# Filter planes, expert weights and first head weights, each issued at an earlier point of the program

## The chip, the cores and the metric

One core of a Trainium2 chip runs the whole program. The metric is the time on the device in microseconds (us), the median of several executions.

## The reference

What has to be computed, in order, on x of shape (2, 128, 128, 64):

```python
x = x + _L0_conv_ref(_ln_c(x), ...)     # head attention over rows, tail attention over columns,
                                        # concat [g, head, tail] -> W1 -> silu -> W2
t = _to_tokens(x)
t = t + _L0_ffn_ref(_ln_t(t), ...)      # first experts
x = _from_tokens(t, x)
x = x + _L1_conv_ref(_ln_c(x), ...)     # gated recurrence in the frequency planes, T = 16
t = _to_tokens(x)
t = t + _L1_ffn_ref(_ln_t(t), ...)      # second experts

# experts: each of 32 experts chooses its 8 best of 16384 tokens
logits = einsum('bsd,ed->bse', x, gate_w) + gate_b
probs = softmax(logits, axis=1)
vals, idx = top_k(probs.transpose(0, 2, 1), 8)
pooled = einsum('bked,bke->bed', gathered, topv)
h = gelu(pooled @ weight1 with bias row); out = h @ weight2 with bias row
outputs.at[..., flat_idx].add(out * topv)

# planes: A_f, B_f = fft2 of 7x7 kernels padded to 128x128
mag = sqrt(Ar ** 2 + Ai ** 2 + 1e-08)
scale = 0.95 * sigmoid(mag) / (mag + 1e-08)
Ar = Ar * scale; Ai = Ai * scale
```

## The kernel before

The 128 rows are worked in NG = 32 groups through software pipelines: the head attention (normalise, project, scores, softmax), then the tail attention, W1, W2 and the logits of the first experts, a group a step, with unrolled steps that fill and drain each pipeline. Between the tail's drain and the second convolution stands a serial stage, experts(0): maxima and indices of the logits, a merge of the two halves of the tokens, a gather of the chosen rows, two layers of expert weights, and a scatter back. The A and B planes of the second convolution are built in that stage too, as 8 row products (dft_rows) and 16 column products (dft_columns) on TensorE with 8 + 16 copies by ScalarE, then magnitudes and scales of A. Each engine executes in program order and waits on semaphores; all direct transfers go through the one queue of SyncE. After the second convolution's drain, experts(1) runs alone and ends the program.

Of the kernel before, what the change touches and what calls it, by code (L numbers as in the profile page):

```python
# [28 lines left out]
ZONE = 19 * 1024 + 512  # L29
# [60 lines left out]
def program(nc, x, Wq_h, Wk_h, Wv_h, Wq_t, Wk_t, Wv_t, W1, b1, W2, b2, gate_w, gate_b, weight1, weight2,  # L90
# [3 lines left out]
    with ExitStack() as ctx:  # L94
# [49 lines left out]
        same_e = sb("same_e", [P, TOP])  # L144

# [44 lines left out]
        zs, hid = (carve(G * P) for _ in range(2))  # L190

# [18 lines left out]
        ew1 = carve(E // 2, HID)  # L210
        eb1 = carve(HID, parts=E)
        ew2 = carve(2, E, C)
        ebias = carve(C, parts=B * E)
# [105 lines left out]
        def by_image(v):  # L319
# [5 lines left out]
        V_FFN = ("top", "nmax", "top_at", "at", "low_v", "low_i", "esum", "peak", "low_s", "best", "best_at", "pos", "pick",  # L325
                 "picked", "index", "row", "nbest", "row_at0", "row_at1", "scaled", "total", "inverse", "topv", "diag", "weight0", "weight1",
# [36 lines left out]
        def _(sp):  # L363
# [14 lines left out]
            late_at = -(-LATE // 7)  # L378

# [235 lines left out]
        def _(pe):  # L615
# [17 lines left out]
            pe.wait_ge(s["w_sb"], 2)  # L633
            def transposes(st, k, t):
# [5 lines left out]
                if t or st.on(k - 1):  # L640
                    pe.wait_ge(s["yT"], g)
                for i in range(G):
# [113 lines left out]
            def tail(st):  # L756
# [30 lines left out]
            def dft_rows(k):  # L787
                i = k // (CHUNKS // 4)
                if k >= 2:
                    pe.wait_ge(s["dft_sb"], k - 1)  # L790
                for j in range(2):
                    c = (2 * k + j) % (CHUNKS // 2) * CHUNK
                    mm = nc.tensor.matmul(bank[:, k % 2, j * N:(j + 1) * N], taps[i][:, c:c + CHUNK, :].rearrange("p c q -> p (c q)"),
                                          basis, start=True, stop=True)
                mm.then_inc(s["dft_ps"], 1)

            def dft_columns(n):
                pe.wait_ge(s["dft_sb"], n // 2 + 1)
                if n >= 2:
                    pe.wait_ge(s["plane_sb"], n - 1)  # L800
                for r in range(2):
                    for t in range(2):
                        q = slice(t * 2 * SLOT, (t + 1) * 2 * SLOT)
                        to = bank[:, 2 + 2 * (n % 2) + t, :].rearrange("p (c r v) -> p r c v", c=2, r=2)[:, r]
                        mm = nc.tensor.matmul(to, half_dft[n // 2 % 2][q, n % 2, :], dft[q, r, t * 2 * N:(t + 1) * 2 * N],
                                              start=True, stop=True)
                mm.then_inc(s["plane_ps"], 1)

            def experts(f):
                if f == 0:  # L810

                    pe.wait_ge(s["taps"], 2)
                    pe.wait_ge(s["logits"], NG)
                    pe.wait_ge(s["rows_new"], NG)
                    dft_rows(0)
                    for k in range(CHUNKS // 4):
                        dft_rows(k + 1)
                        dft_columns(2 * k)
                        dft_columns(2 * k + 1)
                for op, src in (("row", row_f), ("topv", topv)):  # L820
# [5 lines left out]
                    if f == 0 and op == "row":  # L826
                        dft_columns(CHUNKS // 2)
                        dft_columns(CHUNKS // 2 + 1)
                        dft_rows(CHUNKS // 4 + 1)
                pe.wait_ge(s["ffn_v"], FFN_V * f + ffn_v("diag"))  # L830
                if f == 0:
                    pe.wait_ge(s["dft_sb"], CHUNKS // 4 + 2)
                nc.tensor.matmul(psV[upto, :], ones[upto, upto], diag.rearrange("p k q -> p (k q)"), start=True, stop=True)\
                    .then_inc(s["ffn_t"], 1)
                if f == 0:
                    dft_columns(CHUNKS // 2 + 2)
                    dft_columns(CHUNKS // 2 + 3)
                    dft_rows(CHUNKS // 4 + 2)
# [11 lines left out]
                nc.tensor.matmul(hidden, select[:, :], eb1, start=True, stop=False)  # L850
                for i in range(4):
                    for j in range(4):
                        mm = nc.tensor.matmul(psP[0][j * 32:(j + 1) * 32, 0:HID], pooledZ[:, j, i * 32:(i + 1) * 32],
                                              ew1[:, 4 * j + i, :], start=False, stop=i == 3)
# [7 lines left out]
                for h in range(2):  # L862
                    for j in range(4):
                        mm = nc.tensor.matmul(psP[0][j * 32:(j + 1) * 32, :], ehT[:, h, j * 32:(j + 1) * 32],
                                              ew2[:, h, TOP * j:TOP * (j + 1), :].rearrange("p e c -> p (e c)"),
# [9 lines left out]
                if f == 0:  # L875
                    dft_columns(CHUNKS - 4)
                    dft_rows(CHUNKS // 2 - 1)
                    for n in range(CHUNKS - 3, CHUNKS):
                        dft_columns(n)

# [80 lines left out]
        def _(act):  # L961
# [88 lines left out]
            def head(st):  # L1050
                if st.on(-2):
                    keep(st, -2)
                if st.on(1):
                    copy_xT(st, 1, 0)
                if st.on(2):
# [11 lines left out]
                if st.on(4):  # L1067
                    mean(st, 4, 0, INPUT)

            def tail(st):  # L1070
# [27 lines left out]
                if st.on(-1):  # L1098
# [7 lines left out]
                    nc.scalar.activation(psD, zs, ACT.Tanh, scale=0.5).then_inc(s["tanh"], 1)  # L1106

# [7 lines left out]
            nc.scalar.activation(masked[:, :], ident[:, :], ACT.Identity, scale=MASKED).then_inc(s["masks"], 1)  # L1115
            act.wait_ge(s["w_ps"], 1)
# [16 lines left out]

            def half_copy(k):
                act.wait_ge(s["dft_ps"], k + 1)
                if k >= 2:
                    act.wait_ge(s["plane_ps"], 2 * k - 2)
                nc.scalar.activation(half_dft[k % 2].rearrange("p j v -> p (j v)"), bank[:, k % 2, 0:2 * N],
                                     ACT.Identity).then_inc(s["dft_sb"], 1)

            def plane_copy(n):
                i, c = n // (CHUNKS // 2), n % (CHUNKS // 2) * CHUNK
                act.wait_ge(s["plane_ps"], n + 1)
                nc.scalar.activation(quad[:, 2 * i:2 * i + 2, :, c:c + CHUNK],
# [586 lines left out]
```

## Time and profile before

| | |
|---|---|
| time, median of 3 runs | 1185.06 us (1184.89 to 1186.25) |
| the profiled execution: its own time | 1183.34 us |
| its span | 1181.6 us |
| TensorE matmul busy | 946.3 us (80%) |
| VectorE busy | 896.4 us (76%) |
| ScalarE busy | 841.8 us (71%) |
| GpSimd busy | 735.3 us (62%) |
| loads of expert weights | 4 of 1024 KB, 10.0 us to landing; 8 of 512 KB, 9.6 us |

Busy time is the union of an engine's instructions; the span is the profiled execution from first to last instruction. In the rows of the timeline the columns are start (us from the span's start), duration, engine and line, operation, what it writes and reads, number of instructions merged, and in brackets the idle time before it with what ended it. DVE is VectorE, ACT ScalarE, POOL GpSimd, PE TensorE.

### The profile page before, as it was taken

The numbers are of one execution on the slowest core, as the hardware profiler recorded it, in microseconds if no ns is written. First come the engines' busy times: TensorE is split into PE (matmuls) and PEld (weight loads), VectorE is DVE, ScalarE is ACT, GpSimd is POOL, SyncE is SP. The second block draws the span as 40 slices with busy tenths as digits, with TensorE's granted clock in tenths as the row PEclk, the third lists the DMA queues.
The fourth block names the chain that finished last, engine by engine and source line by source line (L and its number), as shares of the span: only waits on it lengthen the run. The fifth ranks groups of instructions, "written<-read, shape, count | busy, mean of one in ns | idle before, by whom it ended". The sixth has DMA issues, their size and how long they took to land.

```text
span 1181.6 us, 23339 instructions
## 1 busy us (share of the span) xinstructions
PE 946.3 (80%) x6485; PEld 664.6 (56%) x6485; DVE 896.4 (76%) x1438; ACT 841.8 (71%) x1572; POOL 735.3 (62%) x803
## 2 busy tenths in 40 slices
PE   4999999979999999975556788888888878887423
PEld 3677677656777777754324555556655556555201
DVE  2777777648888888865666888887888887888654
ACT  3777777756777777754875788887788887888320
POOL 4556556416888888872117788886788887887111
PEclk9999999999999999985656899987899997999655
DMA  4433333214443434324602222222222222221280
GB/s 96 87 81 71 80 79 71 63 37 94 90 103 80 106 80 104 75 63 82 76 8 51 44 63 55 53 53 53 45 62 54 53 53 53 53 44 37 59 116 6
DMA packets 297633, 77.82 MB, mean 66 GB/s; under 512 B 292682, under 2 KB 297208, under 8 KB 297592
## 3 DMA queue, kind: packets, MB, share of 16 engines
q1 hardware_dynamic: 296360, 76.68, 31.2%
q0 software_dynamic: 512, 0.53, 0.2%
q8 instruction: 19, 0.31, 0.1%
q14 instruction: 22, 0.18, 0.1%
q10 hardware_dynamic: 720, 0.12, 0.1%
HBM read 51.85 MB, written 25.43 MB: 65 GB/s over the span
## 4 chain that ended last, share of the span: by engine, by line
DVE 18%; issue 11%; ACT 8%; PE 7%; POOL 3%; DMA 2%; DVEq 1%; ACTq 0%; POOLq 0%; SPq 0%
DVE bank L1581 4%; DVE bank L1584 3%; DVE zone L1584 3%; PE bank L894 3%; PE bank L903 1%; DVE zone L1581 1%; DVE zone L1402 1%; ACT logits L1149 1%; POOL zone L587 1%; DVE zone L1662 1%; DVE bank L1652 1%; ACT zone L1271 1%; ACT zone L1328 1%; DMA x_d<-zone 1%; DVE zone L1471 1%
## 5 line engine op out<-in xcount | busy, mean ns | idle before, releaser
L517 POOL TENSOR_TENSOR zone<-zone 128x1024 f32<-128x1024 f32 x64 | 121.4, 1896 | 150.0 <-DVE zone L1411 150.0
L903 PE MATMUL bank<-zone,ident 128*128 128x256 f32 x384 | 114.7, 410 | 24.9 <-DVE zone L1581 16.6
L894 PE MATMUL bank<-Wgblk,zone 128*128 128x128 f32 x768 | 127.4, 316 | 0.0
L894 PEld LDWEIGHTS bank<-Wgblk,zone 128*128 128x128 f32 x768 | 107.5, 217 | 25.4 <-issue 25.4
L1581 DVE TENSOR_TENSOR bank<-zone,bank 128x256 f32<-128x256 f32 (+1 forms) x224 | 112.4, 502 | 9.0
L509 POOL TENSOR_TENSOR zone<-zone 128x512 f32<-128x512 f32 x96 | 103.3, 1076 | 24.0 <-ACT zone L989 14.7
L501 POOL TENSOR_TENSOR zone<-zone 128x512 f32<-128x512 f32 x96 | 101.7, 1059 | 24.7 <-ACT zone L971 15.3
L903 PEld LDWEIGHTS bank<-zone,ident 128*128 128x128 f32 x384 | 72.2, 201 | 57.2 <-DVE zone L1581 36.2
L1379 DVE TENSOR_REDUCE zone<-bank 128x8 f32<-128x1024 f32 x64 | 78.1, 1220 | 34.5 <-PE bank L712 34.5
L1409 DVE TENSOR_REDUCE zone<-zone 128x8 f32<-128x1024 f32 x64 | 77.9, 1217 | 28.2 <-ACT zone L1034 28.2
L1581 DVE TENSOR_TENSOR zone<-zone,bank 128x512 f32<-128x512 f32 (+1 forms) x128 | 76.9, 616 | 18.8 <-PE bank L903 16.5
L587 POOL TENSOR_TENSOR zone<-quad,zone 128x256 f32<-128x256 f32 x128 | 90.9, 735 | 0.0
L737 PEld LDWEIGHTS bank<-zone 128*64 128x64 f32 x1024 | 55.4, 138 | 61.8 <-ACT zone L1041 38.8
L576 POOL TENSOR_TENSOR zone<-quad,zone 128x256 f32<-128x256 f32 x128 | 88.8, 719 | 0.0
L1384 DVE TENSOR_TENSOR zone<-bank,zone 128x1024 f32<-128x1024 f32 x64 | 78.4, 1225 | 5.7 <-DVE zone L1379 2.5
L737 PE MATMUL bank<-zone 128*64 128x128 f32 x1024 | 70.9, 281 | 12.7 <-ACT zone L1041 12.7
L1402 DVE TENSOR_REDUCE zone<-zone 128x8 f32<-128x512 f32 x96 | 65.0, 677 | 20.1 <-ACT zone L979 15.9
L909 PE MATMUL bank<-ident,zone 128*128 128x128 f32 x256 | 42.4, 291 | 46.5 <-DVE zone L1656 42.2
L712 PEld LDWEIGHTS bank<-zone 64*128 64x128 f32 x1024 | 63.8, 192 | 27.8 <-issue 27.8
L1029 ACT ACTIVATE zone<-bank 128x512 f32<-128x512 f32 x64 | 38.3, 598 | 57.6 <-PE bank L689 57.5
L1041 ACT ACTIVATE zone<-bank 128x1024 f32<-128x1024 f32 x64 | 65.5, 1023 | 19.0 <-PE bank L722 17.9
L1395 DVE TENSOR_REDUCE zone<-zone 128x8 f32<-128x512 f32 x96 | 65.4, 681 | 15.6 <-DMA zone<-in_x 8.3
(223 smaller groups left out, 2544.7 us busy)
## 6 DMA issues: line engine op xcount, KB each, us to landing
zone<-in_x SPq DMA_DIRECT2D x128, 128.0 KB, 2.4
zone<-x_d SPq DMA_DIRECT2D x128, 128.0 KB, 2.4
xn_d<-zone SPq DMA_DIRECT2D x64, 128.0 KB, 2.0
zone<-xn_d SPq DMA_DIRECT2D x64, 128.0 KB, 2.4
x_d<-zone SPq DMA_DIRECT2D x64, 128.0 KB, 2.1
out<-zone SPq DMA_DIRECT2D x64, 128.0 KB, 2.1
zone<-in_L_ffn_weight SPq DMA_DIRECT2D x4, 1024.0 KB, 10.0
zone<-in_L_ffn_weight SPq DMA_DIRECT2D x8, 512.0 KB, 9.6
```

The lines of the kernel that those rows point to most:

```text
L501: nc.gpsimd.tensor_tensor(flat(r.dst[m]), flat(r.src[m]), across(r.stats[m][:, 1, :]), ALU.subtract)\
L509: nc.gpsimd.tensor_tensor(flat(r.dst[m]), flat(r.dst[m]), across(r.stats[m][:, 4, :]), ALU.mult)\
L517: nc.gpsimd.tensor_tensor(prob[m], prob[m], den[m][:, 1, :].unsqueeze(2).broadcast_to([P, K, P]), ALU.mult)\
L576: nc.gpsimd.tensor_tensor(half(m_[:, i, :]), plane(p, st), u[:, :, :, h], ALU.mult)\
L587: nc.gpsimd.tensor_tensor(half(n_[:, i, :]), plane(p, st, 1), xr[:, :, :, h], ALU.mult)\
L737: mm = nc.tensor.matmul((psA if t else psO[m])[b * C:(b + 1) * C, q * P:(q + 1) * P], val[m][:, q, b, :], probT[:, b * HALF + q, :], start ...
L894: mm = nc.tensor.matmul(sigma[:, t, i * P:(i + 1) * P], xT[m][:, i * P:(i + 1) * P], Wgblk[:, t, :], start=False, stop=i == G - 1)
L903: mm = nc.tensor.matmul(mixed[:, o * K * CH:(o + 1) * K * CH], w[:, :], products[:, i, :], start=sign == 0, stop=sign == 1)
L1379: nc.vector.tensor_reduce(peak, all_scores, AX_X, ALU.max).then_inc(s["peak"], 1)
L1384: nc.vector.tensor_tensor(prob[m], all_scores, peak.unsqueeze(2).broadcast_to([P, K, P]), ALU.subtract)\
L1409: nc.vector.tensor_reduce(den[m][:, 0, :], prob[m], AX_X, ALU.add).then_inc(s["den"], 1)
L1581: did(V.tensor_tensor(out, a, b, op))
```

## The change

Four things are moved. (1) The first four dft_rows with their copies, and six of the columns, stand in the last four steps of the tail pipeline; the rest stand at the head of experts(0), ahead of everything else there. (2) Expert weights get places of their own and are loaded at steps 2, 4 and 6 of the tail (first experts; the second half of weight2 after the logits) and at the last step of the second convolution (second experts). (3) In both experts stages the merge of candidates comes ahead of the exponential sums, which go behind the row numbers; the sum of A's squares goes ahead of the shares (L1512 of before), and the scaled planes partly move from the convolution's first steps to the end of experts(0). (4) At the program's start the reciprocal root of the first group and the head's weights stand ahead of the tail's weights.

```diff
         mixer = carve(TOP, B * E, parts=B * E)
+        assert taken[0] <= attention_end, taken[0]
+        taken[0] = attention_end
         half_dft = [carve(2, N) for _ in range(2)]
+        first_half = carve(E, C)
         assert taken[0] <= PLANE_ZONE, taken[0]
-        spare = Bim[:, :, :].rearrange("p v c -> p (v c)")[:, 0:TOK // 8].bitcast(BF16)
+        ew1 = (zone[:, PLANE_ZONE:].rearrange("p (a h) -> p a h", h=HID),
+               Bre[:, :, :].rearrange("p v c -> p (v c)").rearrange("p (a h) -> p a h", h=HID))
+        whole = Bim[:, :, :].rearrange("p v c -> p (v c)").rearrange("p (h e c) -> p h e c", h=2, e=E)
+        ew2 = ((first_half, second_half), (whole[:, 0], whole[:, 1]))
...
-        V_FFN = ("top", "nmax", "top_at", "at", "low_v", "low_i", "esum", "peak", "low_s", "best", "best_at", "pos", "pick",
-                 "picked", "index", "row", "nbest", "row_at0", "row_at1", "scaled", "total", "inverse", "topv", "diag", "weight0", "weight1",
+        V_FFN = ("top", "nmax", "top_at", "at", "low_v", "low_i", "best", "best_at", "pos", "pick",
+                 "picked", "index", "row", "nbest", "row_at0", "row_at1", "esum", "peak", "low_s", "scaled", "total", "inverse", "topv", "diag", "weight0", "weight1",
                  "sum", "mean", "centred", "ssq", "weight", "weighted", "pooled", "mixer0") + tuple(
                      f"{k}{i}" for i in range(1, TOP) for k in ("same", "mixer")) + ("emask", "efold", "eout", "new")
         A_FFN = ("exp0", "exp1", "ebest", "emax", "sq", "lnv", "rstd", "pooledT", "gelu", "turned")
...
             late_at = -(-LATE // 7)
+
+            def first_weights(f):
+                for q in range(2):
+                    sp.dma_start(ew1[f][q * C:(q + 1) * C, :, :], weight1[f][q::2, 0:C, :].rearrange("e d h -> d e h"))\
+                        .then_inc(s["ew_in"], 16)
+                sp.dma_start(eb1[:, :], weight1[f][:, C, :]).then_inc(s["ew_in"], 16)
+
+            def second_weights(f, h):
+                for q in range(2):
+                    o = h * P + q * P // 2
+                    sp.dma_start(ew2[f][h][q * P // 2:(q + 1) * P // 2, :, :],
+                                 weight2[f][:, o:o + P // 2, :].rearrange("e p o -> p e o")).then_inc(s["ew2_in"], 16)
+
+            def second_bias(f):
+                for b in range(B):
...
                     load(st, 3, 1, by_column(xn_d))
                 if st.on(-1):
                     load_again(st, -1, 1, by_column(x))
+                if st.turn is None and st.n == 2:
+                    first_weights(0)
+                if st.turn is None and st.n == 4:
+                    second_weights(0, 0)
+                if st.turn is None and st.n == 6:
+                    second_bias(0)
...
-                for i in range(2):
-                    sp.wait_ge(s_rst[i], 32 * (NG // 2) * (f + 1))
-                sp.wait_ge(s["logits"], NG * (f + 1))
-                for q in range(2):
-                    sp.dma_start(ew1[q * C:(q + 1) * C, :, :], weight1[f][q::2, 0:C, :].rearrange("e d h -> d e h"))\
-                        .then_inc(s["ew_in"], 16)
-                sp.dma_start(eb1, weight1[f][:, C, :]).then_inc(s["ew_in"], 16)
+                if f == 0:
+                    sp.wait_ge(s["logits"], NG)
+                    second_weights(0, 1)
                 sp.wait_ge(s["ffn_v"], FFN_V * f + ffn_v("low_i"))
...
-                for h in range(2):
-                    for q in range(2):
-                        o = h * P + q * P // 2
-                        sp.dma_start(ew2[q * P // 2:(q + 1) * P // 2, h, :, :],
-                                     weight2[f][:, o:o + P // 2, :].rearrange("e p o -> p e o")).then_inc(s["ew2_in"], 16)
-                for b in range(B):
-                    sp.dma_start(ebias[b * E:(b + 1) * E, :], weight2[f][:, HID, :]).then_inc(s["ew2_in"], 16)
...
+                if st.turn is None and st.n == NG - 1:
+                    sp.wait_ge(s["ahead_did"], ahead_did(st, "n4"))
+                    first_weights(1)
+                    for h in range(2):
+                        second_weights(1, h)
+                    second_bias(1)
...
             pe.wait_ge(s["w_sb"], 1)
             for b in range(B):
                 q = slice(b * C, (b + 1) * C)
+                nc.tensor.matmul(psS[0][q, 0:C], wraw[:, 1, :], wraw[:, 0, :], start=True, stop=True)
+                nc.tensor.matmul(psP[0][q, 0:C], wraw[:, 2, :], w1T[:, 1, :], start=True, stop=True)
+                mm = nc.tensor.matmul(psV[q, 0:C], ident[0:C, 0:C], w1T[:, 0, :], start=True, stop=True)
+            mm.then_inc(s["w_ps"], 1)
+            for b in range(B):
+                q = slice(b * C, (b + 1) * C)
+                nc.tensor.matmul(psS[1][q, 0:C], wraw[:, 4, :], wraw[:, 3, :], start=True, stop=True)
+                nc.tensor.matmul(psP[1][q, 0:C], wraw[:, 5, :], w1T[:, 2, :], start=True, stop=True)
                 for i in range(2):
-                    nc.tensor.matmul(psS[i][q, 0:C], wraw[:, 3 * i + 1, :], wraw[:, 3 * i, :], start=True, stop=True)
-                    nc.tensor.matmul(psP[i][q, 0:C], wraw[:, 3 * i + 2, :], w1T[:, 1 + i, :], start=True, stop=True)
                     nc.tensor.matmul(psD[q, i * E:(i + 1) * E], (ident, centred)[i][0:C, 0:C], gwT[:, i, :], start=True, stop=True)
-                nc.tensor.matmul(psV[q, 0:C], ident[0:C, 0:C], w1T[:, 0, :], start=True, stop=True)
                 mm = nc.tensor.matmul(psA[q, 0:C], w2raw[:, :], ident[0:C, 0:C], start=True, stop=True)
...
+            def dft_rows(k):
+                i, to = k // (CHUNKS // 4), 6 if k < CHUNKS // 4 else k % 2
+                if k == 0:
+                    pe.wait_ge(s["taps"], 2)
+                    pe.wait_ge(s["z"], NG)
+                elif k < CHUNKS // 4:
+                    pe.wait_ge(s["dft_sb"], k)
+                elif k < CHUNKS // 4 + 2:
+                    pe.wait_ge(s["logits"], NG)
+                    pe.wait_ge(s["rows_new"], NG)
+                else:
+                    pe.wait_ge(s["dft_sb"], k - 1)
+                for j in range(2):
+                    c = (2 * k + j) % (CHUNKS // 2) * CHUNK
+                    mm = nc.tensor.matmul(bank[:, to, j * N:(j + 1) * N], taps[i][:, c:c + CHUNK, :].rearrange("p c q -> p (c q)"),
+                                          basis, start=True, stop=True)
...
+            def dft_columns(n):
+                pe.wait_ge(s["dft_sb"], n // 2 + 1)
+                if n >= 2:
+                    pe.wait_ge(s["plane_sb"], n - 1)
+                else:
+                    pe.wait_ge(s["sub"], 2 * NG)
+                    pe.wait_ge(s["pT"], 2 * NG)
...
+                if st.turn is None and st.n == -1 and t == 0:
+                    pe.wait_ge(s["w_sb"], 3)
...
                     transposes(st, 2, 1)
+                if st.turn is None and st.n > NG:
+                    k = st.n - NG - 1
+                    dft_rows(k)
+                    if k:
+                        dft_columns(2 * k - 2)
+                        dft_columns(2 * k - 1)
...
-                if st.on(1):
+                if st.on(1) and not (st.turn is None and st.n == -1):
                     copy_xT(st, 1, 0)
-                if st.on(2):
+                if st.on(2) and not (st.turn is None and st.n == -2):
...
+                if st.turn is None and st.n == NG:
+                    for i in range(2):
+                        v = taps[i][SECOND:SECOND + KS, :, KS:2 * KS]
+                        nc.scalar.activation(v, v, ACT.Identity, scale=-1.0).then_inc(s["taps"], 1)
+                if st.turn is None and st.n > NG:
+                    k = st.n - NG - 1
+                    half_copy(k)
+                    if k:
+                        plane_copy(2 * k - 2)
+                        plane_copy(2 * k - 1)
...
             act.wait_ge(s["w_ps"], 1)
...
                 q = slice(b * C, (b + 1) * C)
+                nc.scalar.activation(Gblk[0][q, q], psS[0][q, 0:C], ACT.Identity, scale=float(C) ** -0.5)
+                nc.scalar.activation(Vblk[0][q, q], psP[0][q, 0:C], ACT.Identity)
+                last = nc.scalar.activation(W1blk[q, q], psV[q, 0:C], ACT.Identity)
+            last.then_inc(s["w_sb"], 1)
+            copy_xT(Step(-1), 1, 0)
+            act.wait_ge(s["w_ps"], 3)
+            for b in range(B):
+                q = slice(b * C, (b + 1) * C)
+                nc.scalar.activation(Gblk[1][q, q], psS[1][q, 0:C], ACT.Identity, scale=float(C) ** -0.5)
+                nc.scalar.activation(Vblk[1][q, q], psP[1][q, 0:C], ACT.Identity)
                 for i in range(2):
-                    nc.scalar.activation(Gblk[i][q, q], psS[i][q, 0:C], ACT.Identity, scale=float(C) ** -0.5)
-                    nc.scalar.activation(Vblk[i][q, q], psP[i][q, 0:C], ACT.Identity)
                     nc.scalar.activation(gate_blk[i][q, b * E:(b + 1) * E], psD[q, i * E:(i + 1) * E], ACT.Identity)
-                nc.scalar.activation(W1blk[q, q], psV[q, 0:C], ACT.Identity)
                 last = nc.scalar.activation(W2blk[q, q], psA[q, 0:C], ACT.Identity, scale=0.5)
             last.then_inc(s["w_sb"], 1)
             attention(act, head, tail, -4, 28, NG + 5, begun=2)
             act.preload_act_table_set("natural_log_exp_and_others")
...
-                        nc.scalar.activation(v, v, ACT.Identity, scale=-1.0).then_inc(s["taps"], 1)
-                    half_copy(0)
-                    for k in range(CHUNKS // 4):
-                        half_copy(k + 1)
-                        plane_copy(2 * k)
-                        plane_copy(2 * k + 1)
+                    for k in range(CHUNKS // 4, CHUNKS // 2 + 1):
+                        if k < CHUNKS // 2:
+                            half_copy(k)
+                        plane_copy(2 * k - 2)
+                        plane_copy(2 * k - 1)
                     exps_summed()
                     act.wait_ge(s["plane_sb"], CHUNKS // 2)
...
                 if f == 0:
-                    plane_copy(CHUNKS // 2)
-                    half_copy(CHUNKS // 4 + 1)
-                    for n in range(CHUNKS // 2 + 1, CHUNKS // 2 + 4):
-                        plane_copy(n)
-                    half_copy(CHUNKS // 4 + 2)
+                    act.wait_ge(s["plane_v"], plane_v("sum"))
+                    magnitude("ln0", part(p2, 0), part(p1, 0), ACT.Ln, bias=1e-8)
                 done("centred")
                 nc.scalar.activation(esq, erow, ACT.Square).then_inc(s["ffn_a"], 1)
                 done("ssq")
                 nc.scalar.activation(erstd, esumr, ACT.Ln, bias=EPS_T, scale=1.0 / C).then_inc(s["ffn_a"], 1)
                 act.wait_ge(s["ffn_a"], FFN_A * f + ffn_a("lnv"))
                 nc.scalar.activation(erstd, erstd, ACT.Exp, scale=-0.5).then_inc(s["ffn_a"], 1)
-                if f == 0:
-                    act.wait_ge(s["plane_v"], plane_v("sum"))
-                    magnitude("ln0", part(p2, 0), part(p1, 0), ACT.Ln, bias=1e-8)
                 fed("pooledT")
                 act.wait_ge(s["ffn_p"], f + 1)
...
-                if st.turn is None and st.n == -3:
-                    plane_copy(CHUNKS - 4)
-                    half_copy(CHUNKS // 2 - 1)
-                    plane_copy(CHUNKS - 3)
-                    squared_scale(0)
-                if st.turn is None and st.n == -2:
-                    squared_scale(1)
...
                 did(V.tensor_copy(i16[:, 0:TOP], pack[upto, 0:TOP]))
                 if f == 0:
                     bias_parts()
-                told("exp1")
-                did(V.tensor_reduce(pack[:, TOP + 1:TOP + 2], esum, AX_X, ALU.add))
-                did(V.tensor_copy(pack[:, TOP:TOP + 1], top[:, 0:1]))
-                after("peak")
-                did(V.tensor_copy(sums2[:, 0, :], pack[upto, TOP:TOP + 2]))
-
                 dve.wait_ge(s["merged"], 32 * (f + 1))
-                after("low_s")
+                after("low_i")
                 did(V.max(best, v16))
                 after("best")
...
+                told("exp1")
+                did(V.tensor_reduce(pack[:, TOP + 1:TOP + 2], esum, AX_X, ALU.add))
+                did(V.tensor_copy(pack[:, TOP:TOP + 1], top[:, 0:1]))
+                after("peak")
+                did(V.tensor_copy(sums2[:, 0, :], pack[upto, TOP:TOP + 2]))
+                if f == 0:
+                    magnitudes()
                 told("emax")
...
                     did(V.tensor_copy(weight[h, :], psA[h, TOP:2 * TOP][:, part]))
-                if f == 0:
-                    magnitudes()
...
+                    scaled_planes(0)
+                    squared_plane(0)
             experts(0)
...
-                if st.turn is None and st.n in (-3, -1):
-                    scaled_planes((st.n + 3) // 2)
+                if st.turn is None and st.n == -3:
+                    scaled_planes(1)
                 if st.turn is None and st.n == -2:
-                    squared_plane(0)
+                    squared_plane(1)
                 if st.on():
                     squared("r0 too")
                     stt(V4, d2, -2.0, power, ALU.mult, ALU.add)
```

## Rows read from the trace of the kernel before

**Rows 1.** The timeline, first 34 us: GpSimd's scaling of the first group.
```profile
17.39 1.04 POOL L509 TENSOR_TENSOR zone<-zone 128x512 f32<-128x512 f32 x1 [8.18 <-ACT zone L989]
```

**Rows 2.** The timeline, last step of the tail's drain and experts(0).
```profile
543.93 1.12 PE L656 MATMUL bank<-ident,zone 128*128 128x128 f32 x4 [1.90 <-POOL zone L509]
...
552.12 3.79 PE L805 MATMUL bank<-Amag,zone 64*128 64x256 f32 x16
...
572.19 7.12 ACT L1149 ACTIVATE logits<-quad 128x4096 f32<-128x4096 f32 x2
...
581.51 4.42 DVE L1356 TENSOR_TENSOR logits<-logits 128x4096 f32<-128x4096 f32 x1
...
586.91 0.42 DVE L1529 TENSOR_REDUCE zone<-zone 128x4 f32<-128x256 f32 x1 [0.97 <-DMA zone<-x_d,zone]
```

**Rows 3.** The chain of waits, last 92 us (start, duration, what).
```profile
1143.64 6.10 DMA zone<-out,zone
...
1174.73 2.20 DMA out<-zone
```

More of the change, by code:

```diff
@@ L28 @@
 TINY = 1e-30
-ZONE = 19 * 1024 + 512
+ZONE = 19 * 1024 + 256
 EARLY, LATE = 15, 39
@@ L144, in program @@
         same_e = sb("same_e", [P, TOP])
+        eb1 = sb("eb1", [E, HID])
+        ebias = sb("ebias", [B * E, C])
         quad = sb("quad", [P, 4, N, CH])
@@ L190, in program @@
         zs, hid = (carve(G * P) for _ in range(2))
+        attention_end = taken[0]
         taken[0] = rows_end
@@ L209, in program @@
         taken[0] = 0
[L210 to L213, printed above, removed]
+        second_half = carve(E, C)
+        taken[0] = rows_end - TOK // 8
+        spare = carve(TOK // 8).bitcast(BF16)
         top = carve(TOP)
@@ L378, in _ @@
             late_at = -(-LATE // 7)
+            def first_weights(f):
[10 more added lines that the diff above has]
+                for b in range(B):
+                    sp.dma_start(ebias[b * E:(b + 1) * E, :], weight2[f][:, HID, :]).then_inc(s["ew2_in"], 16)
             def by_row(v):
@@ L631, in _ @@
                 mm = nc.tensor.matmul(psA[q, 0:C], w2raw[:, :], ident[0:C, 0:C], start=True, stop=True)
             mm.then_inc(s["w_ps"], 1)
-            pe.wait_ge(s["w_sb"], 2)
+            def dft_rows(k):
[14 more added lines that the diff above has]
+                                          basis, start=True, stop=True)
+                mm.then_inc(s["dft_ps"], 1)
@@ new lines, in dft_columns @@
+            def dft_columns(n):
[5 more added lines that the diff above has]
+                    pe.wait_ge(s["pT"], 2 * NG)
+                for r in range(2):
+                    for t in range(2):
+                        q = slice(t * 2 * SLOT, (t + 1) * 2 * SLOT)
+                        to = bank[:, 2 + 2 * (n % 2) + t, :].rearrange("p (c r v) -> p r c v", c=2, r=2)[:, r]
+                        mm = nc.tensor.matmul(to, half_dft[n // 2 % 2][q, n % 2, :], dft[q, r, t * 2 * N:(t + 1) * 2 * N],
+                                              start=True, stop=True)
+                mm.then_inc(s["plane_ps"], 1)
@@ L641, in transposes @@
                     pe.wait_ge(s["yT"], g)
+                else:
+                    pe.wait_ge(s["w_sb"], 1)
                 for i in range(G):
@@ L783, in tail @@
                     transposes(st, 2, 1)
-            attention(pe, head, tail, -2, 28, NG + 5)
[L787 to L807, printed above, removed]
+                if st.turn is None and st.n > NG:
[4 more added lines that the diff above has]
+                        dft_columns(2 * k - 1)
+            attention(pe, head, tail, -2, 28, NG + 5)
             def experts(f):
                 if f == 0:
[L812 to L815, printed above, removed]
-                    for k in range(CHUNKS // 4):
-                        dft_rows(k + 1)
-                        dft_columns(2 * k)
-                        dft_columns(2 * k + 1)
+                    for k in range(CHUNKS // 4, CHUNKS // 2 + 1):
+                        if k < CHUNKS // 2:
+                            dft_rows(k)
+                        dft_columns(2 * k - 2)
+                        dft_columns(2 * k - 1)
+                    pe.wait_ge(s["plane_sb"], CHUNKS)
                 for op, src in (("row", row_f), ("topv", topv)):
@@ L849, in experts @@
                 hidden = psP[0][:, 0:HID]
-                nc.tensor.matmul(hidden, select[:, :], eb1, start=True, stop=False)
+                nc.tensor.matmul(hidden, select[:, :], eb1[:, :], start=True, stop=False)
                 for i in range(4):
@@ L853, in experts @@
                         mm = nc.tensor.matmul(psP[0][j * 32:(j + 1) * 32, 0:HID], pooledZ[:, j, i * 32:(i + 1) * 32],
-                                              ew1[:, 4 * j + i, :], start=False, stop=i == 3)
+                                              ew1[f][:, 4 * j + i, :], start=False, stop=i == 3)
                 mm.then_inc(s["ffn_t"], 1)
@@ L864, in experts @@
                         mm = nc.tensor.matmul(psP[0][j * 32:(j + 1) * 32, :], ehT[:, h, j * 32:(j + 1) * 32],
-                                              ew2[:, h, TOP * j:TOP * (j + 1), :].rearrange("p e c -> p (e c)"),
+                                              ew2[f][h][:, TOP * j:TOP * (j + 1), :].rearrange("p e c -> p (e c)"),
                                               start=h == 0, stop=h == 1)
@@ L874, in experts @@
                 mm.then_inc(s["ffn_t"], 1)
[L875 to L879, printed above, removed]
             experts(0)
@@ L1068, in head, with half_copy, plane_copy @@
                     mean(st, 4, 0, INPUT)
+            def half_copy(k):
+                act.wait_ge(s["dft_ps"], k + 1)
+                if k >= 2:
+                    act.wait_ge(s["plane_ps"], 2 * k - 2)
+                nc.scalar.activation(half_dft[k % 2].rearrange("p j v -> p (j v)"), bank[:, 6 if k < CHUNKS // 4 else k % 2, 0:2 * N],
+                                     ACT.Identity).then_inc(s["dft_sb"], 1)
+            def plane_copy(n):
+                i, c = n // (CHUNKS // 2), n % (CHUNKS // 2) * CHUNK
+                act.wait_ge(s["plane_ps"], n + 1)
+                nc.scalar.activation(quad[:, 2 * i:2 * i + 2, :, c:c + CHUNK],
+                                     bank[:, 2 + 2 * (n % 2):4 + 2 * (n % 2), :].rearrange("p t (c r v) -> p r v (t c)", c=2, r=2),
+                                     ACT.Identity).then_inc(s["plane_sb"], 1)
             def tail(st):
@@ L1115, in _ @@
             nc.scalar.activation(masked[:, :], ident[:, :], ACT.Identity, scale=MASKED).then_inc(s["masks"], 1)
+            rstd(Step(-2), 2, 0, INPUT)
             act.wait_ge(s["w_ps"], 1)
@@ L1169, in experts @@
                     nc.scalar.activation(bgrow[:, 2, :], bgrow[:, 2, :], ACT.Identity, scale=-1.0).then_inc(s["masks"], 1)
-                    for i in range(2):
-                        v = taps[i][SECOND:SECOND + KS, :, KS:2 * KS]
-                        nc.scalar.activation(v, v, ACT.Identity, scale=-1.0).then_inc(s["taps"], 1)
-                    half_copy(0)
-                    for k in range(CHUNKS // 4):
-                        half_copy(k + 1)
-                        plane_copy(2 * k)
-                        plane_copy(2 * k + 1)
+                    for k in range(CHUNKS // 4, CHUNKS // 2 + 1):
+                        if k < CHUNKS // 2:
+                            half_copy(k)
+                        plane_copy(2 * k - 2)
+                        plane_copy(2 * k - 1)
                     exps_summed()
@@ L1233, in experts @@
                         magnitude(f"inv{h}", part(p2, h), part(p2, h), ACT.Exp, scale=-1.0)
-            def squared_scale(h):
-                act.wait_ge(s["plane_v"], plane_v(f"scale{h}"))
-                magnitude(f"square{h}", part(p3, h), part(p2, h), ACT.Square)
+                    for h in range(2):
+                        act.wait_ge(s["plane_v"], plane_v(f"scale{h}"))
+                        magnitude(f"square{h}", part(p3, h), part(p2, h), ACT.Square)
             experts(0)
@@ L1318, in conv1 @@
                     did(A.activation(aside, tr[m], ACT.Identity))
-                if st.turn is None and st.n == -3:
-                    plane_copy(CHUNKS - 2)
-                    plane_copy(CHUNKS - 1)
                 if st.on(3):
@@ L1512, in experts @@
                 did(V.tensor_tensor(ratio[:, 0:2], emax[:, 0:2], sums2[:, :, 1], ALU.mult))
-                after("scaled")
+                after("low_s", "scaled")
                 did(V.tensor_reduce(ratio[:, 2:3], ratio[:, 0:2], AX_X, ALU.add))
@@ L1525, in experts @@
                     did(V.tensor_copy(weight[h, :], psA[h, TOP:2 * TOP][:, part]))
-                if f == 0:
-                    magnitudes()
                 dve.wait_ge(s["gathered"], 16 * LANES * (f + 1))
@@ L1558, in experts @@
                 dve.wait_ge(s["ew2_in"], 16 * SECOND_LOADS * (f + 1))
-                did(V.tensor_tensor(eout, psA[upto, 0:C], ebias, ALU.add))
+                did(V.tensor_tensor(eout, psA[upto, 0:C], ebias[:, :], ALU.add))
                 dve.wait_ge(s["ffn_t"], FFN_T * f + ffn_t("mix"))
@@ L1665, in conv1 @@
                     square_sums(st, 3, 2, INPUT)
-                if st.turn is None and st.n == -1:
-                    squared_plane(1)
             pipeline(dve, conv1, -3, 2, 28, NG + 2)
```

21 lines of the change are left out of this document (removed).

## The prediction

> The two attention pipelines and the second convolution keep their work, so only the serial pieces move: the start, the tail's drain, the two experts stages and the convolution's first steps.
>
> End of the program: the last gather lands 6.10 us after its issue, with four megabytes of weights in flight; a scatter alone takes 2.20 us [rows 3]. With the weights loaded earlier I take 3.9 us off, and 0.4 us for the exponential sums that leave the merge: 4.3 us, all on the final chain.
>
> Start: GpSimd waited 8.18 us, until 17.39, for a reciprocal root that stood behind all weight copies [rows 1]. It can run 5 us sooner, but the first keys still wait for all the weights; I count 3 us, carried through the filled pipeline.
>
> Drain: TensorE had 1.90 us free before the last step's transposes, but two of the steps ahead of the last now hold a pair of columns each, 3.79 us on the first pass of before [rows 2], plus rows and the ScalarE copies behind them. I add 2.5 us (0.5 if the clock stays up, 5 if not).
>
> Experts(0): the gather starts some 2.5 us sooner and is free of the weights, but that buys nothing. About six column pairs remain after the last logits; exponentials, the squares (7.12 us) and the sum of squares (4.42 us), now ahead of the shares, run one after another. From these I get the rows' mean at the same distance behind the logits as at 586.91 [rows 2]: 0. The scaled planes only fill 5 us of VectorE's idle time and delay the first group's statistics by 2 us, while ScalarE's copies vanish: 0.7 us off. The 2 MB loaded in the tail's second step may stall a step: 0.4 us added.
>
> Sum: -4.3 - 3 + 2.5 - 0.7 + 0.4 = -5.1 us, from 1185.06 to 1180.0 us.
>
> The strongest way to the other side: the drain's in-order queues stretch each of its last steps by 3 us and the early weight loads stall several tail steps, eating the start's gain: 1188 us.
>
> I predict 1180.0 us, with 1173.5 to 1185.0 as the range; faster by over 0.2% 0.72, within 0.2% 0.19, slower 0.09.

## The result and the profile after

The changed kernel ran in 1182.42 us (median of 20 runs), the kernel before in 1186.68 us (median of 20). The ratio is 0.9933, with a 95% interval of 0.9906 to 0.9961: the change took 0.67% off, between 0.4 and 0.9%, or 8 us (4.6 to 11.1) of 1185. The ratio leaves out executions that were disturbed, the four slowest of the kernel after (1193.2 to 1195.7 us) among them; over all 20 runs each, the medians are 4.3 us apart and the means (1189.29 and 1183.06 us) 6.2 us. The profiled execution took 1173.89 us, the third shortest of its 20, with a span of 1172.1 us, 9.5 us under the 1181.6 us of before.

The timeline of the kernel after, with the lines that answer to [rows 1] and [rows 2], and the serial places between them (start, duration, engine and line, operation, output and inputs, count, idle time before):

```profile
11.67 1.04 POOL L534 TENSOR_TENSOR zone<-zone 128x512 f32<-128x512 f32 x1 [2.46 <-ACT zone L1021]
...
17.45 2.05 PE L745 MATMUL bank<-zone,Gblk 128*128 128x512 f32 x2 [1.89 <-ACT W2blk L1193]
...
535.38 3.62 PE L692 MATMUL bank<-Amag,zone 64*128 64x256 f32 x15
...
541.75 1.89 PE L692 MATMUL bank<-Amag,zone 64*128 64x256 f32 x15
...
543.64 0.66 PE L720 MATMUL bank<-ident,zone 128*128 128x128 f32 x4
...
546.82 8.69 DVE L1500 MAX8 zone<-logits 128x8 f32<-128x8192 f32 x1 [11.47 <-ACT logits L1046]
...
571.89 1.18 POOL L581 DMA_INDIRECT zone<-x_d,zone  x1 [24.45 <-DVE zone L1532]
...
572.00 7.12 ACT L1199 ACTIVATE logits<-quad 128x4096 f32<-128x4096 f32 x2
...
579.16 4.42 DVE L1385 TENSOR_TENSOR logits<-logits 128x4096 f32<-128x4096 f32 x1 [6.79 <-ACT logits L1199]
...
585.36 0.42 DVE L1557 TENSOR_REDUCE zone<-zone 128x4 f32<-128x256 f32 x1
```

Two lines of the kernel before to set beside them, its first keys and its first gather's issue:

```profile
20.87 2.08 PE L679 MATMUL bank<-zone,Gblk 128*128 128x512 f32 x2 [1.21 <-ACT zone L1000]
...
575.65 1.18 POOL L556 DMA_INDIRECT zone<-x_d,zone  x1 [27.34 <-DVE zone L1509]
```

GpSimd's scaling of the first group stands at 11.67 us instead of 17.39 [rows 1]; the first keys (the first product with Gblk) are at 17.45 us, where before had them at 20.87. In the drain the two column pairs (L692) stand between the logits' steps, the first at 3.62 us and the second at 1.89 us. The rows' mean (L1557) comes at 585.36 us instead of 586.91 [rows 2], and what it waited for is no longer a transfer: VectorE came to it straight from the shares and weights, behind the squares and their sum.

The chain of waits of the kernel after, last part (start, duration, what):

```profile
1137.67 2.35 DMA zone<-out,zone
...
1165.32 2.18 DMA out<-zone
```

The last gather lands 2.35 us behind its issue, against 6.10 [rows 3]; the scatter is as before, 2.18 against 2.20.

To compare kernels, the span is cut at six events that all of them have. "Second group" is the second time that the convolution's product for the next group starts (L1662 of before, L1692 of after), "maxima" the first instruction over all logits in each experts stage, "mean" the first sum over gathered rows. The parts are differences of starts read from the timelines, in us; the kernels in the last four columns are those of the experiments.

| part | before | after | start and end alone | middle alone | planes behind the drain | scaled planes in the convolution |
|---|---|---|---|---|---|---|
| to the first keys | 20.87 | 17.45 | 17.45 | 20.86 | 17.45 | 17.45 |
| keys to first maxima | 526.83 | 529.37 | 526.83 | 528.22 | 525.54 | 528.73 |
| first maxima to mean | 39.21 | 38.54 | 38.28 | 37.05 | 47.08 | 38.55 |
| mean to second group | 74.90 | 74.84 | 74.57 | 76.46 | 74.01 | 75.47 |
| second group to second maxima | 454.60 | 450.25 | 458.75 | 459.19 | 469.58 | 455.26 |
| second maxima to mean | 33.36 | 29.60 | 29.83 | 32.56 | 29.59 | 29.76 |
| mean to the end | 31.83 | 32.05 | 32.09 | 32.06 | 32.05 | 32.08 |
| span | 1181.6 | 1172.1 | 1177.8 | 1186.4 | 1195.3 | 1177.3 |
| span without the fifth part | 727.0 | 721.85 | 719.05 | 727.21 | 725.72 | 722.04 |

The fifth part runs the same instructions in all six kernels, but for the placement of the planes' last pieces in front of it and the weight loads at its end, and yet lies between 450.25 and 469.58 us. A view by stretches shows why (length, busy time and count of each engine, granted clock of TensorE as a share of 2.4 GHz, DMA share, GB/s). The kernel after, its step from the second to the third group, and two neighbouring steps later on (PE, PE loads, DVE, ACT, POOL in this order):

```profile
660.20:673.04 12.84, 11.22 (x61) 7.72 (x61) 11.98 (x26) 10.08 (x20) 10.59 (x16) 1.00 0.28 61
...
784.50:798.50 14.00, 11.07 (x61) 7.72 (x61) 12.27 (x27) 12.27 (x26) 11.22 (x16) 1.00 0.26 56
798.53:815.82 17.29, 15.33 (x61) 11.10 (x61) 12.40 (x27) 12.88 (x27) 11.24 (x16) 0.70 0.21 46
```

In the later two, the 61 matmul records take 11.07 us at a clock of 1.00 and 15.33 us at a mean clock of 0.70, that is with part of the stretch at 1.2 GHz; VectorE's work stays at 12.3 us, and the group is 3.3 us longer. Of the 30 steps from the second group to the last, 4 were 16.9 us or longer before, 3 after, and 6, 6, 9 and 4 in the four experiments. So of the 9.5 us between the two profiled executions, 454.60 - 450.25 = 4.35 us lie in a part that varies by more than that, and 727.0 - 721.85 = 5.15 us lie elsewhere.

The timed runs bear this out, for each has a mean granted clock on record. A straight line through the runs of each kernel, with one slope for all six (9.1 us less for each 0.01 of mean clock), leaves 1.6 us of scatter, where the times of one kernel spread over about 20 us. At a mean clock of 0.905 these lines give the following times, an estimate with about 1 us of uncertainty each (for before, from its 31 runs on the chip of the experiments):

| | before | after | start and end alone | middle alone | planes behind the drain | scaled planes in the convolution |
|---|---|---|---|---|---|---|
| time at mean clock 0.905, us | 1183.4 | 1181.7 | 1177.4 | 1186.8 | 1184.2 | 1181.9 |
| less that of after | 1.7 | 0 | -4.3 | 5.1 | 2.5 | 0.2 |
| spans without the fifth part, less that of after | 5.15 | 0 | -2.80 | 5.36 | 3.87 | 0.19 |

Among the five changed kernels the two rows agree within 1.5 us. Before stands apart, as part of its low clock lies where it costs little: its last part has a mean clock of 0.57 and takes 31.8 us, that of after 0.66 and 32.05 us. At the same mean, before's convolution had the higher clock, so its line says too little of the gain.

### The profile page after: what moved, and what is told of

Its sections match the earlier page's. It is cut to its first block, busy times and chain, and to the rows that moved or that the text cites. A ratio compares the mean times of both kernels' runs of the same rounds, so it can differ in the third digit from the quotient of the medians.

```text
span 1172.1 us, 23344 instructions
## 1 busy us (share of the span) xinstructions
PE 929.4 (79%) x6485; PEld 654.9 (56%) x6485; DVE 895.3 (76%) x1438; ACT 842.9 (72%) x1572; POOL 732.4 (62%) x803
## 4 chain that ended last, share of the span: by engine, by line
DVE 19%; issue 12%; ACT 8%; PE 6%; POOL 2%; DMA 2%; DVEq 1%; ACTq 0%; POOLq 0%; SPq 0%
DVE bank L1611 4%; DVE bank L1614 3%; PE bank L926 3%; DVE zone L1614 3%; PE bank L935 1%; DVE zone L1611 1%; DVE zone L1431 1%; DMA x_d<-zone 1%; ACT logits L1199 1%; DVE zone L1692 1%; ACT zone L1310 1%; ACT zone L1357 1%; PE bank L923 1%; DVE bank L1682 1%; DVE zone L1500 1%
## 5 line engine op out<-in xcount | busy, mean ns | idle before, releaser
L803 PE MATMUL bank<-zone 128*64 128x128 f32 x1024 | 70.9, 281 | 12.7 <-ACT zone L1073 12.7
L1431 DVE TENSOR_REDUCE zone<-zone 128x8 f32<-128x512 f32 x96 | 65.1, 678 | 19.3 <-ACT zone L1011 15.2
L941 PEld LDWEIGHTS bank<-ident,zone 128*128 128x128 f32 x256 | 30.5, 145 | 85.0 <-ACT zone L1032 37.7
```

The source lines that it names most:

```text
L803: mm = nc.tensor.matmul((psA if t else psO[m])[b * C:(b + 1) * C, q * P:(q + 1) * P], val[m][:, q, b, :], probT[:, b * HALF + q, :], start ...
```

## The experiments

The theory: the kernel's serial pieces are separate, and the gain is that of the start (3.4 us) and of the last gather (3.75 us), while drain, first experts and planes about cancel. The rival: the difference comes from the clock in the second convolution, or from the middle part. All four kernels ran on one chip; the kernel before took 1184.94 us there (median of 31 runs).

### Start and end alone

The kernel of before, with these two parts of the change, the places in memory that the early weights need, and nothing else:

```diff
+            rstd(Step(-2), 2, 0, INPUT)
             act.wait_ge(s["w_ps"], 1)
...
+            last.then_inc(s["w_sb"], 1)
+            copy_xT(Step(-1), 1, 0)
+            act.wait_ge(s["w_ps"], 3)
...
+                if st.turn is None and st.n == NG - 1:
+                    sp.wait_ge(s["ahead_did"], ahead_did(st, "n4"))
+                    first_weights(1)
+                    for h in range(2):
+                        second_weights(1, h)
+                    second_bias(1)
```

> The kernel of before with two parts of the change alone: the first head's weights and the first group's reciprocal root first, and the second experts' weights loaded in the last step of the second convolution. Theory of separate serial pieces: the first keys move from 20.87 to about 17.4 us, the last gather lands about 2.35 us behind its issue instead of 6.10, and nothing between moves, so the span falls by 3.1 + 3.75 = 6.9 us, to about 1174.7 us at equal clock; the time to about 1178. Rival, the clock: the 9.5 us between the two profiled executions come from fewer groups of the second convolution in which TensorE's granted clock was low; then this kernel is within 2 us of before where its slow groups are as many as before's.

Measured: 1180.19 us (median of 10), ratio 0.9954 (0.9902 to 1.0006); span 1177.8 us. Its chain of waits at the last gather:

```profile
1143.17 2.52 DMA zone<-out,zone
```

The first keys are at 17.45 us, and from them to the first maxima it takes 526.83 us, to the hundredth what before takes: the 3.42 us of the start arrive behind 500 us of pipeline. The hundredth is luck. Up to the logits of the last full step, 495.34 us behind the keys in before and 495.66 here, the two differ by 0.3 us, and four kernels that have the same code from the keys to there took 494.04 to 495.63 us. The last gather lands in 2.52 us, and the part that holds it is 3.53 us shorter. Outside the fifth part the kernel is 7.95 us below before, the 3.42 and 3.53 us and 1.0 us of small differences; the fifth part is 4.15 us longer, with 6 long steps against 4. The rival fails: with more slow groups than before the span is still 3.8 us shorter. The timing agrees in size but does not exclude zero by itself. This is also the shortest of the six kernels outside the fifth part, 719.05 us against the 721.85 of after, and at equal mean clock (the table above): the rest of the change, added to these two, costs 2.8 us there.

### Middle alone

The kernel after with just those two parts undone (all head and tail weights first; the second experts' weights loaded in their own stage):

```diff
-                if st.turn is None and st.n == NG - 1:
-                    sp.wait_ge(s["ahead_did"], ahead_did(st, "n4"))
-                    first_weights(1)
...
+                else:
+                    sp.wait_ge(s["logits"], 2 * NG)
+                    first_weights(1)
...
-            rstd(Step(-2), 2, 0, INPUT)
```

> The kernel after with those two parts undone: all weights first at the start, the second experts' weights loaded in their own stage; the drain, the first experts and the planes stay as after. Theory of separate pieces: the drain's 2.2 us are paid back by 0.65 us up to the rows' mean, 0.85 us up to the last sum before the scatter, and 1.5 us from there to the third group of the convolution, so the span is 0.8 us (0 to 2) below before, about 1180.8 us at equal clock. The last gather starts a little sooner against the weights' loads than before and should land 4 to 6 us behind its issue. Rival, the clock and TensorE's fuller drain: most of the 9.5 us is in this middle part, and the span is 3 to 6 us below before.

Measured: 1189.33 us (median of 10), ratio 0.9978 (0.9923 to 1.0033); span 1186.4 us. The chain at the last gather, and the step from the second to the third group by stretches:

```profile
1149.00 5.31 DMA zone<-out,zone
```

```profile
662.59:679.63 17.04, 15.34 (x61) 11.11 (x61) 12.06 (x26) 11.19 (x22) 11.26 (x16) 0.70 0.21 46
```

Outside the fifth part it takes 727.21 us, 0.2 us above before, where 0.8 us less was expected, and no gain of the middle part can be seen. The two halves of the change do not quite add up: -7.95 and +0.2 make -7.7 us, and together they measure -5.15. Part of the 2.6 us between is the drain, where the first column pair took 2.62 us in this kernel and 3.62 in the kernel after (below). The gather, again beside the weights' loads, takes 5.31 us to land. The last row also settles a doubt: the kernel after has the same code in this step and took 12.84 us for it at a clock of 1.00, so the short step there was the clock's and not the placement's.

### Planes behind the drain

The kernel after, without rows and columns in the last steps of the tail:

```diff
-                if st.turn is None and st.n > NG:
-                    k = st.n - NG - 1
-                    dft_rows(k)
...
-                    for k in range(CHUNKS // 4, CHUNKS // 2 + 1):
+                    for k in range(CHUNKS // 2 + 1):
                         if k < CHUNKS // 2:
                             dft_rows(k)
```

> The kernel after, with the rows and columns of the planes taken out of the tail's drain: all 8 row products and 16 column products stand at the head of the first experts. If the drain hides them at a price: the last logits come 2.2 us sooner than in the kernel after, but ScalarE has three more half copies and eight... in sum about 8.3 us more work between the last logits and the exponential sums (from 17.5 to about 26 us), so the rows' mean comes about 6.1 us later than after, and the span rises by about 6 us, to 1178 us. Rival: ScalarE's work there was hidden behind the maxima and indices, and the drain placement only costs: the span falls by 2.2 us, to about 1170 us.

Measured: 1184.98 us (median of 12), ratio 0.9977 (0.9929 to 1.0024); span 1195.3 us, with 9 long steps. Its timeline, the first maxima and the first exponentials:

```profile
542.99 8.69 DVE L1485 MAX8 zone<-logits 128x8 f32<-128x8192 f32 x1 [10.07 <-ACT logits L1037]
...
569.00 3.71 ACT L1193 ACTIVATE zone<-logits,zone 128x4096 bf16<-128x4096 f32 x1
```

The maxima come 3.83 us sooner than after. Of this, 1.6 us are there before any plane is touched (the logits of the last full step, 494.04 against 495.63 us behind the keys, with the same code), and 2.2 us are the drain's own price: from those logits to the last ones it took 30.71 us here and 32.93 after. Stretches of single steps show where, first the kernel after, its step with the first column pair and the next one, then the same step of this kernel (length, busy time and count of PE, PE loads, DVE, ACT, POOL, clock, DMA share, GB/s):

```profile
534.53:541.32 6.79, 6.10 (x29) 4.78 (x30) 0.69 (x1) 3.70 (x7) 2.65 (x3) 0.62 0.00 0
541.32:546.01 4.69, 3.68 (x29) 2.65 (x30) 0.00 (x0) 3.44 (x5) 2.10 (x2) 1.00 0.01 3
```

```profile
532.10:537.37 5.27, 2.23 (x8) 1.01 (x8) 0.69 (x1) 1.37 (x4) 3.12 (x3) 0.50 0.00 0
```

The step with the first pair is 1.5 us longer, a step two before it 1.1 us (5.06 against 3.98 us, at a mean clock of 0.75 against 1.00), and the step with the second pair, at a clock of 1.00, is no longer than here without one (4.69 against 4.83 us).

The exponentials start 26.0 us behind the maxima against 17.5, and the rows' mean comes 4.7 us later than after (6.1 were expected). So ScalarE's copies there are not hidden: each stands in front of the exponentials. The drain placement is worth about 4 us against the same planes behind it (725.72 against 721.85 us outside the fifth part). That is no gain against before, which had only the A planes there and most B planes in later places; what they cost there was not measured by itself.

### Scaled planes in the convolution

The kernel after with one piece moved back:

```diff
                     scales()
-                    scaled_planes(0)
-                    squared_plane(0)
...
-                if st.turn is None and st.n == -3:
-                    scaled_planes(1)
+                if st.turn is None and st.n in (-3, -1):
+                    scaled_planes((st.n + 3) // 2)
```

> The kernel after, with the scaled planes and the squared plane of the first half put back into the convolution's first steps. Theory one, VectorE's long two-input operations hold up GpSimd, which issues the scatters: the four scatters take 10.0 us from the first issue to the end as before, instead of 12.7, and the convolution's second and third groups come about 4 us later against its first loads, net about 1.4 us slower than after (0 to 3), span about 1173.5 us. Rival, the scatters were long for another reason (their data, the queue): they stay at 12.7 us, and the kernel is about 4 us slower than after, span about 1176 us.

Measured: 1175.28 us (median of 10), ratio 0.9873 (0.9822 to 0.9923); span 1177.3 us. The timelines, GpSimd's last two scatters with VectorE's work beside them, first of the kernel after:

```profile
610.20 4.49 DVE L1390 SCALAR_TENSOR_TENSOR logits<-zone,logits 128x2048 f32<-128x2048 f32 x2 [4.21 <-ACT logits L1199]
611.18 2.15 POOL L585 DMA_INDIRECT x_d<-zone  x1 [1.47 <-DMA x_d<-zone]
...
614.61 4.49 DVE L1396 TENSOR_TENSOR quad<-quad,logits 128x2048 f32<-128x2048 f32 x2
...
614.81 2.92 POOL L585 DMA_INDIRECT x_d<-zone  x1 [1.48 <-DMA x_d<-zone]
618.96 1.48 SPq L425 DMA_DIRECT2D zone<-x_d  x3
```

and of this experiment:

```profile
610.68 2.21 POOL L585 DMA_INDIRECT x_d<-zone  x1 [1.47 <-DMA x_d<-zone]
...
614.37 0.97 POOL L585 DMA_INDIRECT x_d<-zone  x1 [1.48 <-DMA x_d<-zone]
616.56 7.57 SPq L425 DMA_DIRECT2D zone<-x_d  x6
```

With the scaled planes away the last scatter's issue takes 0.97 us instead of 2.92, and the loads behind it start 10.8 us after the first scatter's issue instead of 12.7 (before: 10.0). The third issue stays long, beside the scales (L1390), which were not moved. The convolution's first two groups then lose more than the scatters gained: from the rows' mean to the second group it takes 75.47 us against 74.84. (That the second group's product starts at 660.20 us in both kernels is a coincidence, as the mean came 0.6 us sooner here.) The sign is that of the forecast net loss of 1.4 us, the size less than half of it, and outside the fifth part the two kernels are 0.2 us apart: the placement is neutral within what a trace can tell. The low ratio is the clock's: the ten runs have a mean clock of 0.912, the twenty of after 0.904, and at equal clock the two kernels are 0.2 us apart. Why these ten had the higher clock is open.

## Why the prediction was right, and where it was not

**The size and the cause.** The forecast was 1180.0 us from 1185.06, 5.1 us less. Measured was a ratio of 0.9933 (0.9906 to 0.9961), about 8 us, with the medians 4.3 us apart, and 5.15 us between the two traces outside the convolution's steady part (from its second group to the maxima of the second experts, whose length follows the granted clock: 450.25 us in one trace, 469.58 in another, with nearly the same code). The main cause is the two places where nothing else runs beside the chain. At the start, the first keys moved from 20.87 to 17.45 us. At the end, the last gather landed in 2.35 us instead of 6.10 since the weights were already in. With these two alone in the kernel of before, the span outside the steady part fell by 7.95 us, of which 3.42 and 3.53 us in these two places; with everything else of the change but not these two, it rose by 0.2 us. That the sum came so close, 5.1 and 5.15, is in part luck: its terms missed by up to 0.7 us each, in both directions.

**Start: 3 us said, 3.4 measured.** The step was that GpSimd's first scaling could run 5 us sooner (it ran 5.7 us sooner) but that the keys still waited for all weights. They did: the kernel after shows 1.89 us of idle before the keys, ended by ScalarE's last weight copy. That the pipeline behind would carry it was an assumption; the runs bear it out within the 1.6 us by which the same code varies there, with 526.83 us from keys to maxima with the start part and without it.

**End: 4.3 us said, 3.8 measured.** The part on the gather was right in size, 3.9 said and 3.75 measured. Its reading of the row was not: not four megabytes but two were in flight, the second-layer weights (4 loads of 512 KB), issued from 1136.30 us on; the first-layer weights had been issued at 1116.39 us, 27 us before the last gather, and such loads took 10 us to land. The other part, 0.4 us for the sums that leave the merge, was wrong: from the maxima to the first gather's issue it took 23.36 us before and 23.36 us after. The three small VectorE instructions had run while the two merge transfers were issued and landed (1134.46 to 1136.80 us in the trace before), so they were not on the chain.

**Drain: 2.5 us added, 2.5 measured in the profiled pair.** From first keys to maxima the three kernels with planes in the drain took 529.37, 528.22 and 528.73 us, the three without 526.83, 526.83 and 525.54: 2.4 us more in the mean. With the planes taken out of the drain alone, the drain itself (last full step to last logits) fell from 32.93 to 30.71 us, 2.2 us. The mechanism was TensorE's order and its clock: the first column pair took 3.62 us of the drain at a granted clock of 0.50 (1.2 GHz), and its step 1.5 us more than without it. TensorE was busy throughout these 4 us, the next pair took 1.89 us at a clock of 1.00 (2.4 GHz), and its step took no longer than without it. Where the first pair took only 2.62 us, its step was 0.9 us shorter. The Trainium skill, "TensorE: Matmul & The Clock Gate", section "What's actually happening", says that the throttled state is the default and that activity releases it; the drain's two column pairs agree with that.

**First experts: 0 said, 0.7 us less measured.** The step said that an earlier gather buys nothing, since six column pairs, exponentials, squares and their sum follow one another. In the kernel after the gather is issued at 571.89 us instead of 575.65, and the rows' mean comes only 0.67 us closer to the maxima. With all planes put behind the drain, that distance grew from 38.5 to 47.1 us, which shows that ScalarE's copies carry it.

**From the experts to the convolution: 0.7 us less said, 0.1 us less measured, and the mechanism was half missed.** The step took VectorE's idle time of 5 us before the first load as free. It was idle, but GpSimd was not: it was issuing scatters, and the scaled planes stretched one issue from 0.97 to 2.92 us. What the convolution's first groups then saved was of the same size. With the scaled planes back in the convolution, the way from the rows' mean to the second group's product took 75.47 us against 74.84, and that issue 0.97 us again.

**Early weights: 0.4 us added, nothing to be seen.** The stretch from the keys to the last full step's logits was 495.63 us with the 2 MB loaded in the tail's second step and 495.66 us in the kernel with only start and end changed. Three more kernels with the early load took 494.04 to 495.42 us, so 0.4 us could not have been told apart.

**The way to the other side** was a drain stretched by 3 us a step and stalled tail steps. Only one column pair ran at the low clock throughout, its step was 1.5 us longer, and no tail step stalled.

**What stays open.** The two traces explain 5.15 us outside the steady part. The timed 8 us may hold some more, which the interval (4.6 to 11.1) allows; the runs follow their mean granted clock so closely (9 us for each 0.01) that a somewhat higher clock in the runs of the kernel after would be enough for it. Whether the change itself alters how often the clock falls in the convolution was not settled: the number of long steps went from 3 to 9 between kernels whose code there is nearly the same. Whether the middle part of the change should stay was not asked, but the runs bear on it: with start and end alone the kernel was 2.8 us shorter outside the steady part than with the whole change, and an estimated 4.3 us shorter at equal mean clock.

## What to carry to other kernels

Look first for the places where one chain runs alone: here each microsecond of a late transfer or of a badly ordered first step was close to a microsecond of the total, and a pipeline of 500 us passed it on. Work moved into a "free" stretch has to be free for every engine that it touches: ask which queue it stands in front of, and whether the engine next to it is issuing the very transfers that end the stretch. Before a small difference between two traces is explained, cut them at common events and see whether the stretch that differs runs the same code at the same granted clock. And measure a change's parts each alone: here two of them did the work, and the rest took some of it back.

## What was not expected of the hardware

- GpSimd's issue of an indirect scatter took 0.97 to 1.00 us alone, 2.92 us beside VectorE's product of two tensors in the on-chip memory (128x2048 each), and 1.35 to 2.28 us beside VectorE's scalar-tensor-tensor with two such inputs. In all nine such cases of the six traces the issue had begun while a VectorE instruction of 2.29 us was running, and it ended 0.84 or 0.85 us behind the end of that one instruction, whatever was left of it; the next VectorE instruction, which followed at once, did not hold it up. An issue that had begun before the VectorE instruction took 0.98 us as ever. The Trainium skill, "SBUF — State Buffer", section "Who interferes with whom", says that a VectorE instruction with two SBUF inputs contends with a GpSimd instruction that reads SBUF; the 2.92 us, which went back to 0.97 when the product was moved away, agree. The same section infers that such a product does not stall GpSimd's descriptor generation; for this indirect issue the measured 2.92 us say otherwise.
- An indirect gather of 4 issues landed 2.35 us behind its last issue with the queue of SyncE empty, and 6.10 or 5.31 us with the second experts' 2 MB of second-layer weights in flight there. The gathers are issued by GpSimd and the weights by SyncE, so separate issuing queues did not keep them apart.
- In a steady pipeline with TensorE busy for 11.07 of 14.00 us, the mean granted clock fell to 0.70 for whole groups, 3 to 9 times in a profiled execution, and each such group cost about 3.3 us. Over 93 timed runs of six kernels, 0.01 of mean clock went with 9.1 us.
